# A four-layer graph kernel on eight cores: broadcast row loads, one queue for the first weights, earlier biases, split low parts and a new order

### Which function is being tuned?

```python
# layer 0: hypergraph convolutions, H = (adj != 0)
h = relu(Dn * H @ (Be * H.T @ (x @ W1.T)) + b1)        # 512 -> 1024
y = conv(layer_norm(h, gamma, beta), W2) + b2 + x      # 1024 -> 512
# layer 1: attention from one vector a
s = x @ w @ a
A = exp(lrelu(8 * tanh((s_i + s_j) / 8))) * adj
out = (A / sum(A) * sum(adj)) @ x @ w
# layer 2: three graph convolutions
x = relu(adj @ (x @ W1) + b1); x = relu(adj @ (x @ W2) + b2); out = adj @ (x @ W3) + b3
# layer 3: 8 heads, softmax + adj + exp(-adj) as weights
out = (softmax(q @ k.T * scale) * LA + LG * adj + LD * exp(-adj)) @ v @ W_out + b_out
```

### Which lines change?

The rows `b1`, `b2` and `a` are now written to all 128 partitions by one broadcast transfer each on SyncE's queue, `b1` after the last piece of W1, the other two after the last piece of W2. The `br` steps go; ScalarE halves `b2` in place in a step `b2`. Piece 0 of W1 moves from ScalarE's queue to SyncE's, behind `x`. The first two biases of layer 2 are loaded behind the two pieces of W_qkv that go to the same buffers' neighbours. GpSimd computes each plain low part in two halves. The list is reordered.

```diff
 SCHEDULE = ...
-h.0 wm.0 wm.3 wm.4 rs1.0 wm.5 S.0 br.0 hd.0 tx.0 txe.0 wc.0 w.0 br.1 w.1 w.2 wm.1 h.1 w.3 wm.2 ya.0 ya.1 bv.0 br.2 tx.1 tx.2 w.4 br.3 txe.1
-ya.2 txe.2 ya.3 relu.0 wm.6 yb.0 xb.0 bv.1 yb.1 xb.1 st1.0 w.5 ce.0 wm.7 yb.2 yb.3 bv.2 gs.0 relu.1 st1.1 hd.1 S.1 bv.3 t2.0 ce.1 y1.2 t2e.0
...
+wm.0 h.0 rs1.0 S.0 tx.0 hd.0 txe.0 wm.3 w.0 w.1 w.2 wm.4 wm.5 ya.0 ya.1 tx.1 txe.1 wc.0 w.3 ya.2 h.1 wm.1 wm.2 ya.3 relu.0 yb.0 bv.0 tx.2
+yb.1 st1.0 wm.6 w.4 yb.2 txe.2 yb.3 w.5 relu.1 wm.7 bv.1 st1.1 hd.1 gs.0 b2.0 S.1 bv.2 xb.0 ce.0 ra.0 y1.2 ce.1 txe.3 tx.3 t2.0 t2.1 gs.1
...
@@ sync
+        def load_row(dst, name, landed):
+            sp.dma_start(dst, ap[name].partition_broadcast(P)).then_inc(landed, 16)
...
         load_x(0)
-        for i in range(1, W1_PIECES - 1):
+        for i in range(W1_PIECES - 1):
             load_weights(sp, i)
         load_x(1)
         load_weights(sp, W1_PIECES - 1)
+        load_row(b1_all, "L0_b1", b1_in)
         load_columns(sp, 1)
...
         for i in range(W1_PIECES + 2, W2_PIECES):
             load_weights(sp, i)
+        load_row(b2_all, "L0_b2", b2_in)
+        load_row(wa_all[:, :], "L1_a", a_in)
...
             wait_rests(sp, FIRST + 2 * k + 2)
             load_qkv(k)
+            load_bias(k)
...
         sp.wait_ge(t3_ps, TILES)
-        for i in range(4):
+        for i in range(2, 4):
             load_bias(i)
@@ gpsimd, split
+            if i < PLAIN:
+                for k in range(2):
+                    last = pool.tensor_tensor(lo[:, k, :], full[:, k, :], hi[:, k, :].bitcast(F32), ALU.subtract)
+                last.then_inc(pool_lo, 1)
+                return
             pool.tensor_tensor(lo, full, hi.bitcast(F32), ALU.subtract).then_inc(pool_lo, 1)
@@ scalar
-        load_weights(act, 0)
-        for row, name, n in ((b1_all, "L0_b1", DH), (b2_all, "L0_b2", D), (wa_all, "L1_a", D)):
-            act.dma_start(row[0:1, 0:n], ap[name].rearrange("(o n) -> o n", o=1)).then_inc(rows_in, 16)
...
-            if step == "br":
-                act.wait_ge(rows_ps, n)
-                if t < 2:
-                    act.copy(b1_all[:, t * D:(t + 1) * D], BR_HOME).then_inc(rows_sb, 1)
...
+            if step == "b2":
+                act.wait_ge(b2_in, 16)
+                act.mul(b2_all, b2_all, 0.5).then_inc(b2_ok, 1)
@@ vector, step relu of tile 0
-                    dve.wait_ge(rows_sb, 2)
+                    dve.wait_ge(b1_in, 16)
@@ tensor
-            if step == "br":
-                pe.wait_ge(rows_in, 3 * 16)
-                if t:
-                    pe.wait_ge(rows_sb, t)
-                row = (b1_all[0:1, 0:D], b1_all[0:1, D:DH], b2_all[0:1, :], wa_all[0:1, :])[t]
-                pe.matmul(BR_HOME, ones[0:1, 0:1].to_broadcast([1, P]), row, start=True, stop=True).then_inc(rows_ps, 1)
             if step == "S":
-                if t == 1:
-                    pe.wait_ge(rows_sb, 4)
```

More of the change, by code:

```diff
@@ L48 @@
 SCHEDULE = [(step, int(index)) for step, index in (entry.split(".") for entry in """
-h.0 wm.0 wm.3 wm.4 rs1.0 wm.5 S.0 br.0 hd.0 tx.0 txe.0 wc.0 w.0 br.1 w.1 w.2 wm.1 h.1 w.3 wm.2 ya.0 ya.1 bv.0 br.2 tx.1 tx.2 w.4 br.3 txe.1
-ya.2 txe.2 ya.3 relu.0 wm.6 yb.0 xb.0 bv.1 yb.1 xb.1 st1.0 w.5 ce.0 wm.7 yb.2 yb.3 bv.2 gs.0 relu.1 st1.1 hd.1 S.1 bv.3 t2.0 ce.1 y1.2 t2e.0
-t2.1 gs.1 xb.2 w.6 rs1.1 txe.3 w.7 tx.3 relu.2 bv.4 y1.3 rs1.2 rs1.3 st1.2 t2e.1 y2.0 rs2.0 w.8 t2.2 ra.0 relu.3 gs.2 ce.2 rs2.1 gs.3 wa.0
@@ L52 @@
[L52 to L63, removed]
@@ L64 @@
-v.6 sm.7 wo.4 av.5 ta.6 x4.4 v.7 rs5.6 bo.6 av.6 ta.7 wo.5 z4.5 av.7 x4.5 bo.7 z4.6 wo.6 wo.7 z4.7 x4.6 x4.7 rs5.7
+wm.0 h.0 rs1.0 S.0 tx.0 hd.0 txe.0 wm.3 w.0 w.1 w.2 wm.4 wm.5 ya.0 ya.1 tx.1 txe.1 wc.0 w.3 ya.2 h.1 wm.1 wm.2 ya.3 relu.0 yb.0 bv.0 tx.2
+yb.1 st1.0 wm.6 w.4 yb.2 txe.2 yb.3 w.5 relu.1 wm.7 bv.1 st1.1 hd.1 gs.0 b2.0 S.1 bv.2 xb.0 ce.0 ra.0 y1.2 ce.1 txe.3 tx.3 t2.0 t2.1 gs.1
+t2e.0 bv.3 xb.1 rs1.1 w.6 xb.2 w.7 t2e.1 y1.3 bv.4 relu.2 rs1.2 y2.0 rs1.3 wa.0 xb.3 rs2.0 u.0 relu.3 st1.2 y2.1 st1.3 t2.2 z1.0 w.8 ce.2
@@ new lines @@
+gs.2 gs.3 ce.3 p.0 u.1 rs2.1 w.9 t2.3 sb.0 y2.2 t2e.2 z1.1 f.0 rs2.2 p.1 x1.0 x1.1 u.2 t2e.3 z1.2 p.2 f.1 rs2.3 t3.0 t3e.0 rs3.0 sb.1 u.3
+rs3.1 y2.3 x1.2 t3.1 z1.3 p.3 t3e.1 xb.4 f.2 sb.2 rs1.4 z2.0 x1.3 txe.4 f.3 xb.5 y3.0 x2.0 z2.1 sb.3 t3e.2 t3.2 tx.4 u.4 y3.1 t3e.3 y1.4
+txe.5 rs3.2 relu.4 t3.3 gs.4 tx.5 z2.2 y3.2 y3.3 xb.6 st1.4 x2.1 y1.5 tx.6 ce.4 t2.4 x2.2 z2.3 txe.6 relu.5 txe.7 t2e.4 st1.5 relu.6 st1.6
+rs1.5 u.5 z1.4 xb.7 ce.5 rs1.6 p.4 u.6 tx.7 y1.6 gs.5 gs.6 y2.4 ce.6 t2e.5 t2.5 t2.6 x2.3 rs3.3 x1.4 rs2.4 w.10 rs1.7 y1.7 relu.7 st1.7 sb.4
@@ new lines @@
+y2.5 t2e.6 ce.7 t2.7 y2.6 u.7 z1.5 gs.7 w.11 rs2.5 t3.4 t2e.7 p.5 f.4 sb.5 y2.7 z1.6 w.12 p.6 t3e.4 x1.5 f.5 x1.6 t3.5 rs2.6 sb.6 z1.7 w.13
+rs2.7 y3.4 f.6 p.7 t3.6 t3e.5 w.14 z2.4 t3e.6 w.15 z2.5 rs3.4 y3.5 f.7 x2.4 x1.7 w.16 m0.0 sb.7 y3.6 m0.1 z2.6 rs3.5 x2.5 t3e.7 t3.7 w.17
+w.18 w.19 w.20 w.21 g0.0 m0.2 g0.1 y3.7 z2.7 m1.0 m1.1 x2.6 w.22 x2.7 w.23 m0.3 w.24 g0.2 rs3.6 g1.0 g0.3 m1.2 w.25 rs3.7 g1.1 m1.3 m2.0
+g1.2 g1.3 b3.0 m2.1 b3.1 z3.0 m2.2 z3.1 g2.0 g2.1 rs4.0 m2.3 g2.2 x3.0 x3.1 bo.0 xp.0 xp.1 rs4.1 g2.3 bo.1 b3.2 cm.0 z3.2 qk.0 b3.3 z3.3
@@ new lines @@
+x3.2 x3.3 xp.2 s.0 rs4.2 xp.3 s.1 v.0 sm.0 bo.2 rs4.3 sm.1 qk.1 ta.0 v.1 av.0 s.2 ta.1 z4.0 wo.0 b3.4 av.1 s.3 sm.2 m0.4 v.2 wo.1 sm.3 ta.2
+bo.3 x4.0 z4.1 g0.4 rs5.0 v.3 m0.5 av.2 ta.3 g0.5 m1.4 wo.2 m1.5 av.3 g1.4 x4.1 z4.2 g1.5 z4.3 wo.3 m0.6 m2.4 m2.5 m0.7 rs5.1 cm.1 g0.6 g0.7
+g2.4 m1.6 b3.5 z3.4 m1.7 z3.5 g2.5 rs5.2 b3.6 x4.2 b3.7 g1.6 x3.4 x3.5 g1.7 m2.6 rs4.4 rs5.3 xp.4 xp.5 m2.7 g2.6 g2.7 x4.3 z3.6 bo.4 qk.2
+x3.6 rs4.5 z3.7 x3.7 xp.6 s.4 xp.7 sm.4 s.5 rs4.6 rs4.7 sm.5 v.4 bo.5 bo.6 qk.3 v.5 ta.4 s.6 s.7 av.4 ta.5 sm.6 rs5.4 v.6 z4.4 wo.4 bo.7
@@ L65 @@
+ta.6 x4.4 sm.7 v.7 av.5 av.6 ta.7 wo.5 rs5.5 z4.5 av.7 rs5.6 x4.5 z4.6 wo.6 wo.7 z4.7 x4.6 x4.7 rs5.7
 """.split())]
@@ L144, in by_graph @@
         return bank2[:, h, 0:CH * HX].rearrange("p (c i) -> p c i", c=CH)
-    BR_HOME = psB[3]
     def flat2(W, k):
@@ L258, in build @@
     vec_in, cols_ps, cols_sb, bv_ok, v_ps, v_sb, wac_ok = sems("vec_in cols_ps cols_sb bv_ok v_ps v_sb wac_ok")
-    rows_in, rows_ps, rows_sb, masks_in, AT_in, adj_in, rsa_ok = sems("rows_in rows_ps rows_sb masks_in AT_in adj_in rsa_ok")
+    b1_in, b2_in, a_in, b2_ok, masks_in, AT_in, adj_in, rsa_ok = sems("b1_in b2_in a_in b2_ok masks_in AT_in adj_in rsa_ok")
     load_in = [sem(f"load_in{i}") for i in range(FIRST)]
@@ L480, in _ @@
                 if t == 0:
-                    pool.wait_ge(rows_sb, 3)
+                    pool.wait_ge(b2_ok, 1)
                 pool.tensor_tensor(X[:, c, :], X[:, c, :], b2_all[:, :], ALU.add).then_inc(xb_ok, 1)
@@ L678, in w_times_a @@
         def w_times_a():
-            dve.wait_ge(rows_sb, 4)
+            dve.wait_ge(a_in, 16)
             dve.wait_ge(rsa_ok, 1)
```

### What did one profiled run look like?

How to read it: one execution, slowest core, us unless ns; L and a number is a source line. 1 busy time by engine, 2 the same in 40 slices (tenths; PEclk the granted TensorE clock), 3 DMA queues, 4 the chain that set the end, 5 groups by cost and what they waited for, 6 DMA issues and landing times.

```text
span 364.3 us, 9205 instructions; the slowest of 8 cores (359.0 to 364.3 us)
## 1 busy us (share of the span) xinstructions
PE 344.3 (94%) x3837; PEld 286.5 (79%) x3837; DVE 242.1 (66%) x513; ACT 144.0 (40%) x370; POOL 91.8 (25%) x132
## 2 busy tenths in 40 slices
PE   8999799999999997799599999999999999999994
PEld 7678588878888885587588898988878889889873
DVE  1899998985877679597544935165677651733776
ACT  2754655222254535273513317254235131154710
POOL 0007004632233368584000350000102600010021
PEclk9989999999999999899699999999999999999999
DMA  6998100170100342423600110000000000000002
GB/s 198 281 300 250 60 2 2 31 202 2 60 31 31 109 153 89 143 61 107 96 27 34 45 31 2 0 2 31 31 2 16 32 0 31 2 2 0 2 31 87
DMA packets 11519, 23.81 MB, mean 65 GB/s; under 512 B 1219, under 2 KB 2131, under 8 KB 11478
## 3 DMA queue, kind: packets, MB, share of 16 engines
q1 hardware_dynamic: 10864, 22.29, 20.3%
q10 hardware_dynamic: 614, 0.93, 0.8%
HBM read 19.02 MB, written 4.19 MB: 64 GB/s over the span
## 4 chain that ended last, share of the span: by engine, by line
PE 48%; DVE 3%; issue 1%; POOL 0%; ACT 0%; POOLq 0%; DVEq 0%
PE ps L956 10%; PE ps L957 9%; PE ps L960 9%; PE ps L1101 4%; PE ps L1100 4%; PE ps L1099 4%; PE ps L950 3%; PE ps L1111 2%; PE ps L1127 1%; PE ps L1079 1%; PE ps L1119 1%; DVE Tl L644 0%; DVE sm L730 0%; DVE AA L901 0%; DVE R L735 0%
## 5 line engine op out<-in xcount | busy, mean ns | idle before, releaser
L440 POOL TENSOR_SCALAR sm<-sm 128x1 f32<-128x1 f32 x40 | 12.5, 312 | 238.8 <-DVE sm L732 177.7
L644 DVE TENSOR_TENSOR Tl<-ps,Th 128x512 fp32r<-128x512 f32 (+1 forms) x96 | 49.2, 550 | 27.6 <-ACT Th L592 10.2
L956 PE MATMUL ps<-W2h,Th 128*128 128x512 f32 x96 | 38.4, 400 | 0.0
L957 PE MATMUL ps<-W2l,Th 128*128 128x512 f32 (+1 forms) x100 | 37.9, 381 | 0.0
L956 PE MATMUL ps<-W1h,Th 128*128 128x512 f32 x80 | 32.1, 401 | 1.2 <-DVE Tl L644 1.1
L957 PE MATMUL ps<-W1l,Th 128*128 128x512 f32 x80 | 31.6, 395 | 0.0
L596 ACT ACTIVATE R<-R 128x512 f32<-128x512 f32 x16 | 10.0, 631 | 46.7 <-DVE R L851 46.7
L442 POOL TENSOR_TENSOR sm<-sm,mhalf 128x1 f32<-128x1 f32 x40 | 26.8, 671 | 3.3
L960 PE MATMUL ps<-W2h,Tl 128*128 128x512 f32 x96 | 24.4, 389 | 0.0
L851 DVE TENSOR_TENSOR R<-ps,E 128x512 f32<-128x512 f32 x16 | 10.8, 689 | 17.5 <-PE ps L960 12.4
L627 ACT ACTIVATE E<-E,sm 128x64 f32<-128x64 f32 x64 | 21.3, 336 | 2.0 <-DVE sm L888 2.0
(11 more groups left out here) (216 smaller groups left out, 873.8 us busy)
## 6 DMA issues: line engine op xcount, KB each, us to landing
X<-in_x SPq DMA_DIRECT2D x8, 256.0 KB, 8.9
E<-in_L_W SPq DMA_DIRECT2D x4, 512.0 KB, 8.1
x<-R SPq DMA_DIRECT2D x8, 256.0 KB, 2.0
X<-x SPq DMA_DIRECT2D x8, 256.0 KB, 3.9
out<-E SPq DMA_DIRECT2D x7, 256.0 KB, 2.0
E<-in_L_W1T SPq DMA_DIRECT2D x3, 512.0 KB, 9.6
E<-in_L_Wqkv SPq DMA_DIRECT2D x2, 768.0 KB, 5.9
AA<-in_L_W2T SPq DMA_DIRECT2D x2, 512.0 KB, 12.9
```

Of the source, the lines that this page charges most:

```text
L440: pool.tensor_scalar(col(c, VE), col(c, MV + 1), eps, None, ALU.add).then_inc(ve, 1)
L644: return dve.tensor_tensor(lo, full, hi.bitcast(F32), ALU.subtract)
L956: pe.matmul(dst, hi[k], W[0][k], start=k == 0, stop=False)
L957: pe.matmul(dst, hi[k], W[1][k], start=False, stop=False)
```

### How long did it take before?

| | us |
|---|---|
| median of 3 runs | 379.9 (365.43 to 381.1) |
| the profiled execution | 366.13 |
| its span on the slowest core (cores 359.0 to 364.3) | 364.3 |
| PE busy | 344.3 (94%) |
| PE weight loads busy | 286.5 (79%) |
| DVE busy | 242.1 (66%) |
| ACT busy | 144.0 (40%) |
| POOL busy | 91.8 (25%) |

### What was predicted before the run?

TensorE, busy 94% of the span, was taken to bound most of the kernel. The sum was 366.1 - 3.8 - 2.4 - 2 = 357.9 us, left at 358, in a range of 353 to 372 us.

### Faster or slower?

Faster: a run takes 2.8% less time than it did.

The changed kernel took 358.1 us (median of 9 runs, 354.41 to 359.28), the kernel before 374.13 us in the same jobs (10 runs, 365.43 to 383.57). The ratio is 0.9724, 95% interval 0.9673 to 0.9775: faster by 2.8%. Part of the executions, here and in the experiments, had one die at a lower clock and are left out of every ratio, and of the two times given for the kernel with the biases and the order behind 134 us; by the ratio the kernel before takes about 358.1 / 0.9724 = 368 us without them. The profiled execution of after took 359.28 us; its cores have spans of 349.3 to 357.5 us.

A forecast was written before the change was run, and what follows sets the result against it.

The forecast's parts named there:

- the biases: Start of layer 2: biases loaded some 40 us earlier let the addition follow its product at once; about 3.8 us go.
- the clock behind them: Right behind the bias wait in layer 2: TensorE's clock at 0.62 and 0.70 costs 2.4 us; most of it goes.
- the start: First 45 us: four products with ones go, 4.5 us of TensorE; 2 us counted, as VectorE and transfers keep their work.
- The new order may return a little elsewhere, or gain a little: Reordered list, no place named: a small loss or gain, given no size; the forecast was left at 358 us.
- the strongest way to the other side: First weights land later, so the start loses 3.5 us, and the clock falls elsewhere for 2.4: 368.2 us; no separate chance.
- Halving GpSimd's low parts changes no total and no path that I see: 0: GpSimd's low parts, each computed in two halves: no effect on any total or path seen, 0 us.

The follow-up runs named there:

- the start alone: The changed kernel up to about 134 us, then the order of before with all four biases loaded late; ratio 1.002 to the kernel before, 368.2 us.
- the row sums late: The changed kernel with only VectorE's sum of the adjacency rows put back to its later place; ratio 0.9654 to the kernel before, 354.59 us.

### Why the prediction came true in its number, and what carried it

The prediction said 358 us and a chance of 0.62 for faster by over 2%; measured were 358.1 us and a ratio of 0.9724. The number stood on a sum of terms for the biases, the clock behind them and the start, and of these the first two held in kind, the third failed, and the largest part of the gain was in none of them.

- **The main cause.** The whole gain comes from the early biases and from the new order of the steps behind 134 us, the last tiles of layer 1 and the first of layer 2. With these two alone the products of layer 3 start at 210.3 us on the average of the cores, with the whole change at 210.7, before at 220.4. The rest of the change alone gives a ratio of 1.002 (0.9996 to 1.0044).
- **Biases loaded earlier: about 3.8 us of waiting go, and most of 2.4 us of low clock. Right in kind, too large.** With only the two biases moved the kernel took 362.7 against 367.63 us (ratio 0.9872), 4 to 5 us for the 6.2 forecast. Both terms were read on the slowest core. The wait was 3.8 us there, where it is largest, and 2.95 on the average of eight. At half clock behind it the slowest core worked for 5.3 us, worth 2.7 (the 2.4 came from the mean clock of stretches that are in part idle); on the average of eight the kernel had 3.5 us less at half clock with this edit, worth at most 1.75. The loads moved forward by 38 and 27 us, not both by 40; either was early enough.
- **"The new order may return a little elsewhere, or gain a little": this step failed by 6 us.** In the kernel before, TensorE stood 1.5 us at 142 us ahead of a product of layer 1, and 3.0 us at 148 us ahead of one of its last mixings, on every core. Both times it stood for VectorE: an addition that could have run earlier stood just ahead of the low part that TensorE's product needs, and took 2.88 us beside a long instruction of GpSimd where it takes 0.74 alone, and the factors of the mixing were computed behind steps that could wait. The new order moves the addition 10 us forward and the factors ahead of those steps. With the order behind 134 us added to the biases, both waits are gone and 3.4 us less pass at half clock: 4.5 + 1.7 = 6.2 us, and 6.1 measured. That the whole new order does it is measured; that these two moves carry it is read from the traces.
- **"So I count 2 us of the 4.5" for the start: this step failed; it is 0.** At the mixing of tile 4 in layer 1 both kernels stand at the same time (133.7 and 133.6 us). VectorE's sum of the adjacency rows was moved ahead of the landing of its transfer. On six of eight cores VectorE waited for it, up to 3.6 us, and TensorE idled 2.4 to 4.3 us behind it, with its clock at 0.60 from 40 to 45 us on the slowest core. With that one step put back, tile 4 stood at 132.3 us, 1.4 us earlier than in the kernel before, and the kernel took 354.59 us (ratio 0.9654). So the start can give 1.4 of the 2 us counted (its edits, the halves among them, were not taken apart), and the moved sum took it back. The forecast had named later landings as the strongest way to the other side, with 3.5 us; this transfer did land 5.4 us later on the average (37.0 for 31.6 us), but cost what the start won and no more.
- **"Halving GpSimd's low parts changes no total and no path that I see: 0": this step failed by about 1 us.** Without the halves an addition on VectorE took 2.87 instead of 1.77 us and TensorE stood 1.67 instead of 0.58 us behind it. The kernel's ratio without halves was 0.9776 (0.9719 to 0.9833), too wide to show it in the time.

So 8.2 us were forecast as 6.2 + 2 + 0, and about 10 us came as 4 + 6 + 0. The number was met by luck: the gain was 2 us larger than forecast, and the sum had started from 366.1 us where the kernel before takes about 368. The range (353 to 372 us) held by the first term and by a term that had been left at zero. The predicted time is no proof of its reasons.

The half clock follows idle time, though not each time. On the slowest core before it came behind the stall at 148 us (0.88 from 150 to 160 us) and within the one at 177; where these stalls went, it went, and the changed kernel has 0.83 from 160 to 170 us behind its own wait of 2.35 us. But one core of the kernel before had stalls of 2.97 and 2.98 us in the same places and stayed at full clock. The Trainium skill describes such a clock in "TensorE: Matmul & The Clock Gate", Part 1: the array falls to 1.2 GHz when it idles and activity releases it to 2.4 GHz. The traces agree: the granted clock has only the levels 1.0 and 0.5 in the profiled executions, and apart from the kernel's first 20 us and its end the lower one comes behind a stall or within one.

### What carries over to other kernels?

Before pricing one wait, list all waits of the bounding engine over the stretch that the change reorders, on several cores: here the waits that a new order removes were worth more than the one that the diff names. Then ask of each what the engine it waits for was doing just before: here VectorE was busy with a step that could have come earlier, and the bounding engine's own order hardly mattered. And an engine that works through a list in order must not be given a step whose transfer lands later than the steps behind it are needed: the row sums stopped VectorE for up to 3.6 us, and the halving of b2, in the experiment with the two rows loaded late, stopped ScalarE for 7.

### What did the hardware show that was not expected?

- **A long GpSimd instruction holds up a VectorE instruction with two operands in SBUF until it ends.** An addition of 0.74 us took 2.87 us when it began 0.37 us into a GpSimd instruction of 2.68 us, and 1.77 us when that was two instructions; the two then took 3.27 us together. The Trainium skill states it in "SBUF — State Buffer", "Who interferes with whom": such an instruction takes its second input through the read port shared with GpSimd, and the share is an exclusive lock. The trace agrees: the addition ended 0.56 us after the long instruction. It adds that cutting the GpSimd instruction in two lets VectorE in between. The same pair met at 139 us in the kernel before, 2.88 us on every core, and 1.78 where only the start and the halves were changed; TensorE's wait behind it was 1.5 and 0.55 us.
- **While two broadcasts of a 2 KB row to 128 partitions were under way, the transfers ran at 90 to 93 GB/s for 6 us with all DMA engines busy** (24 to 30 us, slowest core of after), where before 264 to 371 were moved. With the two rows loaded later it was 294 to 316 in the same stretch. The size varies from core to core: one other core of the same execution had 134, 100 and 69 GB/s in the three stretches of 2 us, the others 112 to 370. What sets it stays open. The broadcast of b1, earlier in the same queue, showed no such dip.
- **The half clock adds to what a stall costs.** TensorE stood at it for 9.0 us per core on the average in before, 12.4 with the start alone, 3.8 after, and not at all with the row sums late, the last microseconds of the kernel left out. The same kernel has it on some cores and not on others: 0 to 13.7 us in before.
